# A graph attention layer: where in a stretch the running maximum is turned, and in how many copies its rows are placed

**Profiler page.** The page is one execution under the profiler, slowest core; times in us unless marked ns, Lnnn a source line. Parts: engine busy times, 40 slices in busy tenths (PEclk is TensorE's granted clock), DMA queues, the critical chain, the costliest instruction groups (busy, mean ns, idle before and its releaser), DMA issues.

```text
span 1803.0 us, 29796 instructions
## 1 busy us (share of the span) xinstructions
PE 1465.1 (81%) x12132; PEld 562.3 (31%) x12272; DVE 1093.1 (61%) x1621; ACT 1186.6 (66%) x1153; POOL 420.1 (23%) x629
## 2 busy tenths in 40 slices
PE   5454674978797979797979797979788999989896
PEld 2111111212121212121212121212122226989896
DVE  7558685667677767866696678757876303222233
ACT  0454774877797969797979797979788994000000
POOL 2223233122313222323141324222331100000000
PEclk8677887998999989898989898989899999999998
DMA  8768595768787977788697959786975452978680
GB/s 202 176 125 184 120 235 98 163 126 203 132 169 133 231 130 158 134 204 157 129 173 184 174 120 195 171 167 124 208 143 124 122 132 39 382 256 279 226 283 19
DMA packets 124305, 303.29 MB, mean 168 GB/s; under 512 B 32561, under 2 KB 32625, under 8 KB 124041
## 3 DMA queue, kind: packets, MB, share of 16 engines
q0 software_dynamic: 64592, 210.93, 57.9%
q1 hardware_dynamic: 57273, 86.24, 15.1%
q10 hardware_dynamic: 2304, 4.20, 0.6%
HBM read 360.89 MB, written 75.56 MB: 242 GB/s over the span
## 4 chain that ended last, share of the span: by engine, by line
PE 33%; issue 28%; DVE 13%; DMA 11%; ACT 10%; POOL 4%; SPq 0%; POOLq 0%; DVEq 0%; ACTq 0%
PE ps L886 16%; DMA off<-rowst 10%; PE ps L889 9%; ACT prob L716 8%; PE ps L876 8%; DVE best L484 4%; POOL off L376 3%; DVE off L474 2%; DVE edge L478 2%; DVE top L522 1%; ACT ps L707 1%; POOL adjb L358 1%; PE ps L847 1%; POOL edges L381 1%; DMA ent<-ent_t 0%
## 5 line engine op out<-in xcount | busy, mean ns | idle before, releaser
L716 ACT ACTIVATE prob<-ps,t_lo 125x1024 f32<-125x1024 f32 x528 | 579.6, 1098 | 256.1 <-PE ps L876 256.1
L707 ACT ACTIVATE ps<-s_bc,t_hi 125x1024 f32<-125x1024 f32 x528 | 590.2, 1118 | 15.8
L886 PE MATMUL ps<-prob,ent 125*64 125x512 f32 x2112 | 589.9, 638 | 7.5 <-ACT denT L725 7.5
L876 PE MATMUL ps<-off,negrow 128*128 128x512 bf16 x916 | 299.6, 398 | 278.9 <-DMA off<-rowst 251.0
L381 POOL DMA_DIRECT2D edges<-edge x264 | 148.7, 563 | 965.8 <-DVE edge L478 947.0
L889 PE MATMUL ps<-prob,ones 125*32 125x256 f32 x4224 | 344.3, 398 | 0.0
L474 DVE TENSOR_SCALAR off<-adjb,code 125x1024 bf16<-125x1024 bf16 x528 | 235.7, 489 | 178.0 <-PE ps L876 177.7
L478 DVE TENSOR_SCALAR edge<-adjb 128x2048 fp8e4<-128x2048 bf16 x264 | 322.2, 1221 | 0.0
L484 DVE TENSOR_TENSOR best<-best,off 125x2048 bf16<-125x2048 bf16 x264 | 321.8, 1219 | 0.0
L938 PE MATMUL ps<-adjb,off 125*128 125x129 f16 x4224 | 247.4, 222 | 10.4 <-issue 5.5
L938 PEld LDWEIGHTS ps<-adjb,off 125*128 125x128 fp8e4 x4224 | 246.0, 99 | 10.8 <-issue 10.7
(11 more groups left out here) (117 smaller groups left out, 447.4 us busy)
## 6 DMA issues: line engine op xcount, KB each, us to landing
adjb<-adj_t POOLq DMA_DIRECT2D x264, 512.0 KB, 8.3
edges<-edge POOLq DMA_DIRECT2D x264, 256.0 KB, 5.6
off<-edges SPq DMA_DIRECT2D x88, 768.0 KB, 5.4
s_bc<-s_row SPq DMA_DIRECT2D x8, 512.0 KB, 8.3
off<-rowst POOLq DMA_DIRECT2D x56, 48.0 KB, 9.8
ent<-ent_t SPq DMA_DIRECT2D x1, 2112.0 KB, 8.9
x_d<-x SPq DMA_DIRECT2D x8, 260.0 KB, 15.8
xs<-x_t SPq DMA_DIRECT2D x8, 256.0 KB, 16.0
```

The source lines that it names most:

```text
L707: A.activation(score[g % 2][0:J], s_bc[0:J, b % 2, :], ACT.Relu, bias=t_hi[0:J, jt:jt + 1]).then_inc(relu_in, 1)
L716: A.activation(prob[0:J, g % PROBS, :], score[g % 2][0:J], ACT.Exp, bias=t_lo[0:J, jt:jt + 1]).then_inc(prob_in, 1)
L876: ins = M(score[g % 2][:, h * HALF:(h + 1) * HALF], negrow[:, :], off[:, at + h * HALF:at + (h + 1) * HALF], start=False, stop=True, skip_ ...
L886: M(ps[h * F:(h + 1) * F, 4, :], ent[0:J, jt, :], pr[:, h * HALF:(h + 1) * HALF], start=fresh, stop=True, skip_group_check=True)
```

**Timings so far.**

- median of three runs: 1805.97 us
- profiled execution, its time: 1804.86 us
- profiled execution, its span: 1803.0 us
- TensorE busy: 1465.1 us (81%)
- VectorE busy: 1093.1 us (61%)
- ScalarE busy: 1186.6 us (66%)
- GpSimd busy: 420.1 us (23%)
- TensorE idle before L876 until the rows' DMA: 251.0 us, 18 times; the longest wait 26.4 us
- DMA `off<-rowst`, share of the chain that ended last: 10%

**Task.**

```python
# x: 8192 x 64, adj: 8192 x 8192 of 0 and 1, entity: 8192 x 64
# layer 0
scores = (x @ W @ a1)[:, None] + (entity @ W @ a2)[None, :]
e = where(scores > 0, scores, 0.2 * scores)
e = where(adj > 0, e, -9e15)
h = elu(softmax(e, axis=1) @ entity + x)
x = layernorm(x + h)
# layer 1
a = (adj == 1); x1 = a @ x / a.sum(axis=1)
x = layernorm(x + concatenate([x1, x], axis=1) @ weight + bias)
```

**Modification.** The four stretches of the first block are 6, 7, 9 and 11 pairs instead of 5, 7, 9 and 12. Later stretches turn `best` in front of tile 18 (before: the 10th tile from the end, 24 or 22), the parts in front of tile 21 (before: 7th from the end), and ScalarE takes the rows at tile 21 (before: 6th from the end); in the first block these are 6, 4 and 3 tiles from the end instead of 3, 1 and 1. Rows are placed with up to 9 pairs in one copy instead of 4, and are issued behind the first pair of the next stretch (the first stretch's: behind its own last pair) instead of the fourth. VectorE's chain from the turned maximum to the parts (`stats`) is parted from the folding (`close_best`), and for stretches 1 to 3 comes after the first sweep of the next stretch. Some steps of the epilogue move by one pair or six tiles.

```diff
--- before.py
+++ after.py
@@ -31,7 +31,7 @@
 RING = 24
 SLOTS = 6
 ESLOTS = 6
-SPREAD = 4
+SPREAD = 9
 SPLIT = 112
 WARM = 10
 LEAD = 21
@@ -55,9 +55,10 @@
 EPS = 1e-5
 VEC_EVERY = 6
 
-UNITS = [(0, k0, k1) for k0, k1 in ((0, 5), (5, 12), (12, 21), (21, BP))]
+UNITS = [(0, k0, k1) for k0, k1 in ((0, 6), (6, 13), (13, 22), (22, BP))]
 UNITS += [(b, k0, k1) for b in range(1, BLOCKS) for k0, k1 in ((0, 17), (17, BP))]
 U = len(UNITS)
+TURN_BEST, TURN_PARTS, TAKE_ROWS = (6, 18), (4, 21), (3, 21)
 
 
 def first_pair(u):
@@ -74,6 +75,10 @@
 
 def closes(u):
     return UNITS[u][2] == BP
+
+
+def ahead(u):
+    return 1 <= u <= 3
 
 
 def by_vector(g):
@@ -382,10 +387,10 @@
                 if q + SLOTS < TOTAL:
                     load_adj(q + SLOTS)
                 b, k = divmod(q, BP)
-                if b >= 2 and k == 4:
+                if b >= 2 and k == 5:
                     power(b - 2)
                 for u in range(U - 1):
-                    if q == first_pair(u + 1) + 3:
+                    if q == first_pair(u + 1) - (u == 0):
                         place_rows(u)
             place_rows(U - 1)
             power(BLOCKS - 2)
@@ -498,19 +503,23 @@
 
             STATS = 8
 
-            def stats(u):
-
-                at[0] = 0
+            def close_best(u):
+
                 b = UNITS[u][0]
-
-                def step(ins):
-                    link(ins, stat_step, u * STATS)
-
                 dve.wait_ge(best_up, first_pair(u) + pairs_of(u))
                 V.tensor_tensor(best16[0:J, :], best[0:J, 0:IB], best[0:J, IB:PW], ALU.min).then_inc(best_in, 1)
                 if closes(u) and b + 1 < BLOCKS:
                     dve.wait_ge(best_in, u + 1)
                     clear_best(b + 1)
+
+            def stats(u):
+
+                at[0] = 0
+                b = UNITS[u][0]
+
+                def step(ins):
+                    link(ins, stat_step, u * STATS)
+
                 if u == 0:
                     dve.wait_ge(mean_ps, 1)
                     V.tensor_reduce(mean_e[:], ps[:, 7, :].rearrange("p (t f) -> p f t", f=F),
@@ -623,16 +632,20 @@
                         item_logits(b)
                     sweep(q0 + k)
                     relus_behind(q0 + k)
+                    if k == 0 and ahead(u - 1):
+                        stats(u - 1)
                     if u >= 3 and closes(u - 3):
-                        if k == 3:
+                        if k == 4:
                             add_elu(b - 2)
-                        if k == 5:
+                        if k == 6:
                             split_x1(b - 2)
                     if u >= 2 and k == n - 3:
                         evac(u - 2)
                         if closes(u - 2):
                             weigh(b - 1)
-                stats(u)
+                close_best(u)
+                if not ahead(u):
+                    stats(u)
 
             V.memset(x16_all[:, JT - 1, :], 0.0).then_inc(x2_clear, 1)
             last = BLOCKS - 1
@@ -765,11 +778,11 @@
                         take_sums(u - 1)
                     if t == 3 and not opens(u):
                         exp_decay(u)
-                    if u + 1 < U and t == n - (1 if early else 6):
+                    if u + 1 < U and t == (n - TAKE_ROWS[0] if early else TAKE_ROWS[1]):
                         take_rows(u + 1)
                     if t == 3 and closes(u) and 1 <= b < BLOCKS - 1:
                         take_items(b + 1)
-                    if t == 19 and opens(u) and b:
+                    if t == 25 and opens(u) and b:
                         exp_elu(b - 1)
                     if g + 2 < G:
                         relu(g + 2)
@@ -908,9 +921,9 @@
                         if closes(u) and 1 <= UNITS[u][0] < BLOCKS - 1:
                             pe.wait_ge(srows_in, UNITS[u][0] + 2)
                         turn_sums(u - 1)
-                    if u + 1 < U and t == n - (3 if early else 10):
+                    if u + 1 < U and t == (n - TURN_BEST[0] if early else TURN_BEST[1]):
                         turn_best(u + 1)
-                    if u + 1 < U and t == n - (1 if early else 7):
+                    if u + 1 < U and t == (n - TURN_PARTS[0] if early else TURN_PARTS[1]):
                         turn_parts(u + 1)
                     if t + 1 == n and u + 1 < U:
                         pe.wait_ge(rows_ld, rows_due(u + 1))
```

More of the change, by code:

```diff
@@ L499, in _ @@
             STATS = 8
+            def close_best(u):
+                b = UNITS[u][0]
+                dve.wait_ge(best_up, first_pair(u) + pairs_of(u))
+                V.tensor_tensor(best16[0:J, :], best[0:J, 0:IB], best[0:J, IB:PW], ALU.min).then_inc(best_in, 1)
+                if closes(u) and b + 1 < BLOCKS:
+                    dve.wait_ge(best_in, u + 1)
+                    clear_best(b + 1)
             def stats(u):
@@ L507, in step @@
                     link(ins, stat_step, u * STATS)
[L509 to L513, removed]
                 if u == 0:
```

**After the run.** Run time went down by 10.1%.

The changed kernel takes 1622.44 us (median of three, 1622.34 to 1624.16) against 1805.97 us: a ratio of 0.8988, with a 95% interval of 0.8967 to 0.9008, or 183.5 us less. The profiled execution has a span of 1620.6 us, against 1803.0 us.

What follows compares the result with a forecast made beforehand. ScalarE was taken to set layer 0's pace, idle 256 us behind TensorE's wait for row copies; 28 and 35 us stay, so 193 go: 1806 - 193 = 1613 us, 8 times in 10 between 1580 and 1665.

Steps and rivals of the forecast that it cites:

- What held the boundary: Layer 0, end of a stretch: the score matmul waits for the three rows' copy into the ring, about 11 us.
- Larger copies: Row copies into the ring: copies of more tiles move the same bytes; no time was given to them.
- The new wait at tile 18: Later boundaries: TensorE waits for VectorE's folding, 3.6 us in closing stretches, little in others; 14 boundaries keep 28 us idle.
- The start and the first boundaries: Start and four first boundaries of layer 0, where VectorE has no lead yet: about 35 us of ScalarE idle time stay.
- The sum: ScalarE's idle time before the exponential, layer 0: of 256 us, 63 stay and 193 go, 1806 to 1613 us.
- The way to the other side: Tile 18: TensorE waits for VectorE's epilogue work, copies land later; 18 waits of 15 us, 1820 us; chance slower 0.04.

**Why the prediction was right.**

It forecast 1613 us within 1580 to 1665; 1622.4 us were measured. The main cause of the outcome is that TensorE no longer waits for the three rows of a stretch: 251.0 us of such idle time became 32.5 us, and ScalarE, which sets the pace of layer 0, stood idle before its exponential for 76.3 us instead of 256.1 us.

- **What held the boundary.** The prediction read it as a chain with slack in two places: the folded maximum lay ready for about 10 us before it was turned, and the rows, once taken by ScalarE, stood behind the fourth pair's edges in GpSimd's order. The runs bear that out. With the turning alone put back in the later stretches the kernel took 1652.6 us, with the place of the issue alone put back 1652.5 us, and with both 1731.4 us, against 1622.4 us. The two moves cover for each other: either one alone, put on top of the run with both taken back, gives about 79 us, the second another 30.
- **Larger copies.** The prediction gave them no time in the sum. With both moves taken back in the later stretches, copies of at most 4 pairs there gave 1729.7 us and copies of up to 9 pairs 1731.4 us: no difference. Where rows are issued early this was not tested.
- **The new wait at tile 18.** TensorE was forecast to wait there for VectorE's folding, 3.6 us in the stretches that close a block and little in the others; it waited 3.5 and 0.3 us. The term in the sum, 28 us of ScalarE's idle time over 14 boundaries, was right in size: read from its timeline ScalarE stands there before the exponential for 29.3 us, though at seven boundaries alone, for 2.8 to 5.2 us each; with the maximum turned at tile 20 instead, where VectorE has folded in time, it does not stand there at all. But this is not the whole price of tile 18. The kernel at tile 20 took 1583.7 us, 38.8 us less than at tile 18. The sum left out that ScalarE also stands before it copies the turned parts to `rowst`, 8.0 us more at tile 18 than at tile 20.
- **The start and the first boundaries.** The prediction kept 35 us of ScalarE's idle time before the exponential there; its timeline has 39.7 us. Another 7.2 us lie at a place that the sum did not name: early in the second block TensorE stands for 6.4 us until VectorE has written `s_col`, the items' part of the scores of the next block. That wait was there before the change too, with 3.9 us. Most of the gain at the first boundaries is the earlier issue: with the issue alone put back there the kernel took 1672.9 us, 50.4 us more, for 49.4 us of longer waits of TensorE for the rows. With all else taken back, apart from small moves of epilogue steps, the change in the first five stretches is worth 72.4 us (1802.1 against 1729.7 us), and the change in the later ones 107.3 us (1729.7 against 1622.4 us).
- **The sum.** It let ScalarE keep 28 + 35 = 63 us of its 256.1 us of idle time; it kept 29.3 + 39.7 + 7.2 = 76.2 us, 13 us more. The time came out only 9 us above the forecast, because it fell by 183.5 us where that idle time fell by 179.8 us. These last 4 us are as large as the differences between sets of runs. Two other changes of ScalarE's idle time, which the sum had not considered, cancelled each other: before its copies of the sums 15.5 us became 6.2 us, and before its copies to `rowst` 22.2 us became 31.9 us. That part of the agreement is luck.
- **The way to the other side** was that TensorE would wait at tile 18 for VectorE's epilogue work as long as it had for the rows, 15 us, and that larger copies would land some 10 us later. The wait is there and was put four times too long: it is 3.5 us. The copies did not land later: the slowest row copy took 11.7 us from issue to landing, against 13.6 us before.

TensorE at half clock shows in single instructions: in the kernel before, two score matmuls took 1.03 us directly behind the wait that ended at 756.95, and 0.61 us away from the waits. By the Trainium skill, "TensorE: Matmul & The Clock Gate", section "Wait — 56ns, not 53.3ns?", a matmul of 512 columns starts every 426.7 ns at the lower level and every 215.7 ns at the upper one; twice the difference is an estimate of 0.42 us, and the trace agrees.

**What to carry to other kernels.**

Read a wait on a DMA back to the first value that lay ready unused, and look at each in-order engine on the way: here the value stood 10 us for its turn on TensorE and 6 us for its turn on GpSimd. When a chain has one deadline, the gains of two shortenings don't add; undo them one by one and together before crediting either. And when work is moved earlier until it meets its producer, leave a tile or two of room: turning the maximum two tiles too early cost 39 us, with only seven waits of 3.5 us to be seen on TensorE.

**What the runs showed of the hardware.**

Short waits of TensorE cost more than their length. A wait of 2.5 us was followed by 4 us at a mean granted clock of 0.63, and one of 3.5 us by 4 us at 0.50. With the turning alone put back in the later stretches, twelve waits of 1.1 to 3.4 us, 29.0 us in all, go with a time of 1652.6 us; the kernel that differs from it only in the tiles of turning and copying (20, 23 and 23) has none of these waits and took 1583.7 us. That is 68.9 us, 5.7 us for each wait of 2.4 us in the mean, and 65.5 us of it are idle time of ScalarE before its exponentials and its copies of the sums. How much of this is the clock and how much the lead that ScalarE and TensorE lose on each other was not isolated.

How long a row copy takes from issue to landing does not go with its size. In the changed kernel, by the view of DMA issues (KB each, median us to landing):

```profile
off<-rowst POOLq DMA_DIRECT2D x16, 108.0 KB, 3.7
...
off<-rowst POOLq DMA_DIRECT2D x4, 84.0 KB, 11.1
```

These medians hide an order. At each of the 13 later boundaries of the changed kernel two or three copies are issued one behind the other. The first landed 2.2 to 4.0 us after its issue, whether it had 12 or 108 KB, and the last, of 24 to 96 KB, landed 10.3 to 11.7 us after its own. The next stretch waits for all of them, so the last one counts. The same 108 KB copies took 7.1 us in the median where GpSimd issued the later rows behind the fourth pair:

```profile
off<-rowst POOLq DMA_DIRECT2D x16, 108.0 KB, 7.1
```

At the boundaries with long waits VectorE goes on sweeping, loads and edge stores follow each other closely, and the DMA share there was 1.00 to 1.03; behind the short wait of the changed kernel it was 0.39 when the rows were about to be issued. That the rows wait behind this traffic fits, but no run isolated it. The Trainium skill, "DMA: Bandwidth & Descriptors", section "Anatomy of one DMA — SWDGE (gpsimd) path", fits such a DMA with 2.0 us plus its bytes over 436 GB/s, an estimate of 2.25 us for 108 KB. The quickest row copy of the changed kernel, one of 108 KB, landed in 2.2 us, which agrees to 0.1 us; the medians by size, 3.0 to 11.3 us, do not, and with other traffic in the queues the measured figure is the one to plan with.
